# Product five's residual rows in four pieces on ScalarE's queue, gathers behind the last y store, and a ninth tile buffer

**Trace summary.** The page is one execution under the profiler, slowest core; times in us unless marked ns, Lnnn a source line. Parts: engine busy times, 40 slices in busy tenths (PEclk is TensorE's granted clock), DMA queues, the critical chain, the costliest instruction groups (busy, mean ns, idle before and its releaser), DMA issues.

```text
span 1467.1 us, 20350 instructions
## 1 busy us (share of the span) xinstructions
PE 1394.0 (95%) x7300; PEld 738.3 (50%) x7300; DVE 835.7 (57%) x1311; ACT 450.6 (31%) x979; POOL 244.8 (17%) x355
## 2 busy tenths in 40 slices
PE   6999999999999799999999987999999879999997
PEld 4676666666444344444544532444444334444454
DVE  6877766666224423323322269999999356554044
ACT  4766665655200000000000045666666200000011
POOL 1111111111000100000000000111111277774000
PEclk9999999999999999999999999999999989999999
DMA  9999998997999988788777620004443799999962
GB/s 305 388 387 383 356 326 304 336 315 257 363 375 350 371 318 335 307 324 322 298 296 297 239 72 1 15 18 138 132 130 115 247 361 405 374 390 392 351 234 68
DMA packets 115502, 403.26 MB, mean 275 GB/s; under 512 B 10368, under 2 KB 31456, under 8 KB 93920
## 3 DMA queue, kind: packets, MB, share of 16 engines
q1 hardware_dynamic: 76832, 316.43, 58.3%
q0 software_dynamic: 20144, 75.50, 13.5%
q10 hardware_dynamic: 18448, 10.28, 2.3%
HBM read 337.67 MB, written 64.49 MB: 274 GB/s over the span
## 4 chain that ended last, share of the span: by engine, by line
PE 70%; DMA 10%; DVE 9%; issue 7%; ACT 2%; POOL 0%; ACTq 0%; SPq 0%; DVEq 0%; POOLq 0%
PE acc L1133 10%; PE acc L1134 9%; PE acc L1135 9%; PE pt L1197 4%; DMA region<-in_adj 4%; DMA at_scratch<-region 4%; PE pt L1273 3%; PE pt L1274 3%; PE pt L1275 3%; DVE hT L1017 3%; PE pt L1133 3%; PE pt L1134 3%; PE pt L1135 3%; DMA region<-at_scratch 2%; DVE wz_sb L1018 2%
## 5 line engine op out<-in xcount | busy, mean ns | idle before, releaser
L1133 PE MATMUL acc<-region,yop 128*128 128x512 f16 x681 | 259.5, 381 | 16.0 <-DMA region<-at_scratch 15.8
L1197 PE MATMUL pt<-ident,region 128*128 128x128 f32 x1024 | 243.6, 277 | 21.0 <-DMA region<-in_adj 16.2
L1134 PE MATMUL acc<-region,yop 128*128 128x512 f16 x681 | 259.4, 381 | 0.0
L1135 PE MATMUL acc<-region,yop 128*128 128x512 f16 x681 | 259.4, 381 | 0.0
L965 DVE SCALAR_TENSOR_TENSOR region<-pt,region 128x512 f16<-128x512 f32 x200 | 135.3, 687 | 77.3 <-ACT region L627 77.1
L1197 PEld LDWEIGHTS pt<-ident,region 128*128 128x128 f32 x1024 | 146.1, 143 | 63.7 <-DMA region<-in_adj 11.1
L673 ACT ACTIVATE region<-pt 128x512 f32<-128x512 f32 x256 | 132.8, 602 | 109.5 <-PE pt L1280 95.8
L627 ACT ACTIVATE region<-pt 128x512 f16<-128x512 f32 x200 | 117.2, 596 | 108.8 <-PE pt L1197 88.1
L1017 DVE MAX8 hT<-region 128x8 f32<-128x4096 f32 x32 | 141.2, 4411 | 2.4 <-ACT region L673 2.4
L1133 PEld LDWEIGHTS acc<-region,yop 128*128 128x128 f16 x681 | 66.7, 98 | 98.1 <-issue 15.4
L595 ACT ACTIVATE std<-mv,eps_ln 128x4 f32<-128x4 f32 x32 | 9.5, 297 | 335.7 <-DVE mv L799 335.7
(11 more groups left out here) (234 smaller groups left out, 2155.0 us busy)
## 6 DMA issues: line engine op xcount, KB each, us to landing
region<-at_scratch SPq DMA_DIRECT2D x166, 1280.0 KB, 7.7
region<-in_adj SPq DMA_DIRECT2D x64, 1024.0 KB, 9.9
at_scratch<-region POOLq DMA_DIRECT2D x40, 768.0 KB, 7.3
at_scratch<-region POOLq DMA_DIRECT2D x40, 512.0 KB, 7.4
region<-at_scratch SPq DMA_DIRECT2D x76, 256.0 KB, 2.8
x_scratch<-xout ACTq DMA_DIRECT2D x16, 256.0 KB, 12.7
gath_all<-x_scratch POOLq DMA_DIRECT2D x12, 256.0 KB, 4.1
xin<-at_scratch SPq DMA_DIRECT2D x12, 256.0 KB, 2.7
```

The source lines that it names most:

```text
L1133: nc.tensor.matmul(into, y[:, 0, kt, :], high, start=(kt == first_tile), stop=False)
L1134: nc.tensor.matmul(into, y[:, 0, kt, :], low, start=False, stop=False)
L1135: return nc.tensor.matmul(into, y[:, 1, kt, :], high, start=False, stop=(kt == last_tile))
L1197: ins = nc.tensor.transpose(pt[kt % 4][:, t * P:(t + 1) * P], nat[u % 4][:, t, (kt % TPC) * P:(kt % TPC + 1) * P], ident[:, :])
```

**Timings so far.**

| what | value |
|---|---|
| median of 3 runs | 1470.39 us (1467.98 to 1472.66) |
| the profiled execution, own time | 1469.08 us |
| its span | 1467.1 us |
| TensorE busy | 1394.0 us, 95% |
| VectorE busy | 835.7 us, 57% |
| GpSimd busy | 244.8 us, 17% |
| mean DMA rate over the span | 275 GB/s |
| TensorE's wait for `at_scratch` tiles into `acc` columns after 1135 us | 10.4 us, 3 times |
| mean granted clock | 0.988 |

**Reference program.**

```python
x = layernorm(x + adj @ (scale[:, None] * (adj @ (x @ w0))) + bias0)        # products 0 and 1
x = layernorm(x + relu((inv_deg[:, None] * A_prime @ x) @ w1.T + b1))       # product 2, A_prime from adj
z = leaky_relu(lap_mul(adj, x) @ wz + bz, 0.1)                              # product 3
d2 = maximum(sq[:, None] + sq[None, :] - 2.0 * (z @ z.T), 0.0)              # closeness of all pairs of rows
S = where(ranks < 4, exp(-sqrt(d2 + 1e-10) / 2.0), 0.0)                     # the four nearest of each row
x = layernorm(x + lap_mul(S + adj, x) @ w2 + b2)                            # product 4, and a mix of 4 rows
x = layernorm(x + maximum(concat([x, adj @ x], -1) @ w3.T + b3, 0.0))       # product 5
```

**Change tried.** The four residual loads leave GpSimd's program. ScalarE's program issues them instead, in four pieces of two chunks each: the first after `near_full` and before the epilogue of chunk 0, the others after the epilogues of chunks 1, 2 and 3. VectorE adds the bias per piece, directly ahead of the first residual row of the piece. GpSimd's gathers now stand directly behind the last `y` store and its landing. `t_nat` becomes a ninth tile buffer; it is used for tiles up to number 80 of 100, the last 19 rotate over the other eight, and VectorE's mixing, which writes `t_nat`, waits for `tile_used` to reach 81.

```diff
--- before.py
+++ after.py
@@ -40,7 +40,8 @@
 WIDE = 4
 WIDE5 = 6
 REGION_TILES = 5
-TILE_SLOTS = 8
+TILE_SLOTS = 9
+LAST_TILES = 19
 LATE_ORDER = [4, 3, 2, 0, 1]
 NEAR_BANKS = 4
 FIRST_BANKS = 3
@@ -48,6 +49,7 @@
 COPY_ORDER = [0, 1, 2, 3, 7, 4, 5, 6]
 LAST = 5
 X3_BUFFERS = 3
+RES_PIECES = 4
 WIDE_AT = {i: i - 8 for i in range(8, 32)}
 FIRST_NEAR = 5
 SUMS_AHEAD = 4
@@ -73,6 +75,8 @@
     KT = N // P
     NCH = N // CHUNK
     NAT_UNITS = KT // TPC
+    TILES = (KT - KEPT) * WIDE
+    PIECE = NCH // RES_PIECES
     XT_PART = KT // X_PARTS
     UPC = (KT - KEPT) // UNIT
     assert D == P and UPC * UNIT + KEPT == KT and NCH % 2 == 0
@@ -144,7 +148,8 @@
         sqT = gath_all[:, :, :, :].rearrange("p t r f -> p (t r f)").bitcast(BF16)
         tiles = tiles + [held[:, :, :].rearrange("p t f -> p (t f)").bitcast(F16).rearrange("p (h n) -> p h n", h=2)
                          for held in (xin, xout)]
-        tiles = tiles + [region[:, near_end:near_end + tile_elems].rearrange("p (h n) -> p h n", h=2)]
+        tiles = tiles + [region[:, near_end:near_end + tile_elems].rearrange("p (h n) -> p h n", h=2),
+                         t_nat[:, :, :].rearrange("p t f -> p (t f)").bitcast(F16).rearrange("p (h n) -> p h n", h=2)]
         assert len(tiles) == TILE_SLOTS
         ident = sb("ident", [P, P], F32)
         w0_sb, wz_sb = (sb(n, [D, D], F32) for n in ("w0_sb", "wz_sb"))
@@ -246,7 +251,7 @@
         tile_used = sem("tile_used")
         late_loaded_unit = [sem(f"late_loaded_unit{s}") for s in range(UPC)]
         late_used = sem("late_used")
-        res_loaded = sem("res_loaded")
+        res_loaded = [sem(f"res_loaded{q}") for q in range(RES_PIECES)]
         gath_used, x3_used = sem("gath_used"), sem("x3_used")
         x3_loaded = [sem(f"x3_loaded{t}") for t in range(X3_BUFFERS)]
         gath_loaded = [sem(f"gath_loaded{t}") for t in range(TPC)]
@@ -305,6 +310,16 @@
 
         def late_loads(k):
             return LATE_SLOTS[:k + 1].count(LATE_SLOTS[k])
+
+        def tile_slot(n):
+            first_last = TILES - LAST_TILES
+            return n % TILE_SLOTS if n < first_last else (first_last + (n - first_last) % (TILE_SLOTS - 1)) % TILE_SLOTS
+
+        def tile_loads(n):
+            return [tile_slot(b) for b in range(n + 1)].count(tile_slot(n))
+
+        def tile_before(n):
+            return max([b for b in range(n) if tile_slot(b) == tile_slot(n)], default=None)
 
         def each_chunk(eng, body, unrolled=2):
             for c in range(unrolled):
@@ -418,11 +433,11 @@
                     n = (kt - KEPT) * WIDE + c
                     if n == REGION_TILES:
                         sp.wait_ge(zT_read, NCH)
-                    if n >= TILE_SLOTS:
-                        sp.wait_ge(tile_used, n - TILE_SLOTS + 1)
-                    sp.dma_start(tiles[n % TILE_SLOTS].rearrange("p h n -> p (h n)"),
+                    if tile_before(n) is not None:
+                        sp.wait_ge(tile_used, tile_before(n) + 1)
+                    sp.dma_start(tiles[tile_slot(n)].rearrange("p h n -> p (h n)"),
                                  at_dram[c, u, :, k * 2 * CHUNK:(k + 1) * 2 * CHUNK]
-                                 ).then_inc(tile_loaded[n % TILE_SLOTS], 16)
+                                 ).then_inc(tile_loaded[tile_slot(n)], 16)
                 if kt in LATE_AT:
                     sp.wait_ge(near_used, KT - 1 if LATE_AT[kt] == 0 else KT)
                     load_late(LATE_AT[kt])
@@ -542,12 +557,6 @@
                     pool.wait_ge(yop_ready, nth(YOP, "y", g))
                     pool.wait_ge(xT_full, nth(XT, 4, g))
                     load_x2(g + 2)
-
-
-            pool.wait_ge(near_full, KT * NCH)
-            x2_rows = x_dram[2].rearrange("(c t p) f -> p t c f", p=P, t=TPC)
-            for t in range(TPC):
-                pool.dma_start(res_rows(t // 2, 0, NCH)[:, :, t % 2, :], x2_rows[:, t, :, :]).then_inc(res_loaded, 16)
 
 
             pool.wait_ge(near_used, KT)
@@ -743,9 +752,19 @@
                     scale_yw(g)
 
 
+            def load_residual(q):
+                x2_rows = x_dram[2].rearrange("(c t p) f -> p t c f", p=P, t=TPC)[:, :, q * PIECE:(q + 1) * PIECE, :]
+                for t in range(TPC):
+                    act.dma_start(res_rows(t // 2, q * PIECE, PIECE)[:, :, t % 2, :], x2_rows[:, t, :, :]
+                                  ).then_inc(res_loaded[q], 16)
+
             act.wait_ge(xT_ready, nth(XTS, 4, NCH - 1))
+            act.wait_ge(near_full, KT * NCH)
+            load_residual(0)
             for c in range(SUMS_AHEAD):
                 act_epilogue(act, 4, c, None)
+                if 0 < c < RES_PIECES:
+                    load_residual(c)
             for c in range(NCH):
                 act_finish(act, 4, c)
                 if c + SUMS_AHEAD < NCH:
@@ -808,13 +827,15 @@
                 last.then_inc(xout_ready, 1)
                 dve.wait_ge(xout_ready, nth(XIN, p, c))
 
-            def residual_bias():
-                dve.wait_ge(res_loaded, 16 * TPC)
+            def residual_bias(q):
+                dve.wait_ge(res_loaded[q], 16 * TPC)
                 for half in range(2):
-                    held = res_rows(half, 0, NCH).rearrange("p c t f -> p (c t) f")
-                    step(nc.vector.tensor_tensor(held, held, bias[4][:, :].unsqueeze(1).to_broadcast([P, 2 * NCH, D]), ALU.add))
+                    held = res_rows(half, q * PIECE, PIECE).rearrange("p c t f -> p (c t) f")
+                    step(nc.vector.tensor_tensor(held, held, bias[4][:, :].unsqueeze(1).to_broadcast([P, 2 * PIECE, D]), ALU.add))
 
             def residual(c):
+                if c % PIECE == 0:
+                    residual_bias(c // PIECE)
                 dve.wait_ge(nat_full, nth(ALL, 4, c))
                 for t in range(TPC):
                     half, within = divmod(t, TPC // 2)
@@ -1034,10 +1055,9 @@
 
             dve.wait_ge(S_scaled, NCH)
             dve.wait_ge(late_loaded, 16 * LATE_PARAMS)
+            dve.wait_ge(tile_used, TILES - LAST_TILES)
             for c in range(NCH):
                 for t in range(TPC + 1):
-                    if (c, t) == (0, 1):
-                        residual_bias()
                     for ahead in RESIDUAL_AT.get((c, t), []):
                         residual(ahead)
                     if t < TPC:
@@ -1331,8 +1351,8 @@
                         hi, lo = (kept[:, c, kt, h, :] for h in range(2))
                     else:
                         n = (kt - KEPT) * WIDE + c
-                        pe.wait_ge(tile_loaded[n % TILE_SLOTS], 16 * (n // TILE_SLOTS + 1))
-                        hi, lo = (tiles[n % TILE_SLOTS][:, h, :] for h in range(2))
+                        pe.wait_ge(tile_loaded[tile_slot(n)], 16 * tile_loads(n))
+                        hi, lo = (tiles[tile_slot(n)][:, h, :] for h in range(2))
                     last = products(4, late_acc(4, c), kt, hi, lo)
                     if kt == KT - 1:
                         last.then_inc(acc_full, 1)
```

**Forecast.** The prediction took DMA, not TensorE, to limit the stretch at 1150 to 1190 us. Its terms, -4.7 - 0.7 + 1.0 - 1.0 + 0.5, sum to -4.9 us, giving 1465.5 us with a range of 1460.5 to 1471.0 us.

**Effect.** Run time went up by 0.57%.

The kernel with the change takes 1476.99 us in the median (1473.5 to 1482.71), against 1467.92 us of before (1464.58 to 1475.67) in the same comparison, 13 executions each. The ratio is 1.0057 with a 95% interval of 1.0042 to 1.0073: slower, by some 8 to 9 us.

A forecast was written before the change was run, and what follows sets the result against it.

The forecast's parts named there:

- three quarters of the residual taken out of them: At 1150 to 1190 us, 1.57 MB of residual loads move behind the wide tiles: 4.7 us less.
- The ninth buffer: Where the wide tiles run out, one more tile buffer takes one 0.26 MB tile out of the stretch: 0.7 us less.
- Gathers that start 11 us earlier: Some five more 64 KB gathers fall ahead of the last wide tile: 1 us more.
- a clock less low: At the last wide tiles, shorter starvation of TensorE removes part of the low clock: an estimated 1 us less.
- 0.5 us for small stalls: Behind the wide tiles, the moved residual loads fit beside the unit loads and cost only 0.5 us more.
- The strongest way to slower: Late residual pieces on ScalarE's queue stall VectorE, then TensorE, two or three times 5 us: about 1477 us.
- All ways to slower together: The whole kernel becomes slower by over 0.3%, for whatever reason: chance 0.09.

**Why the prediction was wrong.**

The prediction was 1465.5 us with a range of 1460.5 to 1471.0 us. The kernel became slower, 1476.99 us against 1467.92, ratio 1.0057 (1.0042 to 1.0073). Some words first: the wide tiles are the single 256 KB loads for four chunks side by side; the first `hT`, ScalarE's copy of the first finished chunk, marks their end; the last `y` store is GpSimd's last write of the rows that it gathers; the unit loads of 1280 KB are SyncE's, for the chunks behind; the residual is 2.1 MB in four pieces of four 128 KB loads each, the second of them wanted for chunk 2.

The main cause: three of the four residual pieces are asked for behind the wide tiles, on ScalarE's queue, while unit loads are under way. The second piece, wanted by VectorE for chunk 2, is complete only 24.7 us after its issue; VectorE waits 17.2 us, and TensorE, whose next projection needs the bank that VectorE has not read, 13.4 us. With the three pieces left out the span was 15.1 us shorter than that of the changed kernel, and the kernel took 1459.83 us, ratio 0.9934 to the one before. With all four pieces issued at once, early, so with the bytes of the changed kernel, it took 1466.04 us, ratio 0.9969, and had no such wait.

Step by step:

- The wide tiles are limited by DMA, and three quarters of the residual taken out of them are worth 4.7 us. Right: between the kernel that issues all pieces at once and the changed one, the first `hT` of product four moved by 4.5 us against the last `y` store, which is good to about 1 us.
- The ninth buffer gives 0.7 us. Neither borne out nor refuted: alone it moved the first `hT` by 1.2 us, no more than such distances differ between traces, and the kernel's time can't be told from no change (ratio 0.9992, 0.9975 to 1.0009).
- Gathers that start 11 us earlier take back 1 us; a clock less low gives 1 us. The gathers started 7.6 us behind the last `y` store in place of 16.0, 8.4 us earlier and not 11, because GpSimd then waited 6.8 us for that store to land; and as the wide tiles ended earlier too, 12 gathers were issued ahead of the first `hT`, as many as before. So no run shows the 1 us. The granted clock of 1170 to 1190 us rose from 0.61 to 0.83; what that gave by itself is not shown. Of the total of 7.7 us by which the first `hT` came earlier, 4.5 belong to the moved pieces and 1.2 to the ninth buffer by these traces; 2.0 us of gain remain for gathers, clock and the other queue of the residual together, where the prediction had nothing. These were not taken apart.
- Little of the moved loads comes back, 0.5 us for small stalls. This is the step that failed. It was argued from the slack of the unit loads, and these did keep up: behind the wide tiles, from 1180 to 1400 us, TensorE never waited for one. What was not looked at is the moved loads' own consumer: the second piece was wanted 7.5 us after its issue, at 1190.1 us, when VectorE had mixed the last tile of chunk 0. Bytes that fit into the total were not there when wanted. In place of 0.5 us this cost 15.1 us: 13.4 us of wait, and 1.7 us of slower work behind it. The granted clock was 0.50, the lower of the two levels (1.2 GHz), from 1200 to 1212 us, after TensorE had stopped at 1196.6 us, and the first projection behind the wait took 2.05 us where its like takes 0.89, and the three matmuls behind it 0.34 to 0.43 us each where 0.22 is usual.
- The strongest way to slower was named with its mechanism and with about 1477 us: a 256 KB store on ScalarE's queue had landed only after 19.6 us in this traffic, so late pieces would hold VectorE and then TensorE. That is what happened, in one stall of 13.4 us instead of two or three of 5 us, and beside a gain that was larger than forecast, so that the number agrees is partly luck. All ways to slower together had been given a chance of 0.09. The 19.6 us were no outlier: seven such stores on this queue in the trace of the kernel before took 10.3 to 19.9 us, 15.9 us in the median. The 10.3 us that were used in the sum belong to SyncE's queue with large packets.

The balance from the last `y` store to the end: -7.7 us until the first `hT`, and +15.2 us from there to the end (294.9 us in place of 279.7), make the +7.5 us that were measured. With all pieces at once the second stretch took 279.6 us, with three left out 279.8 us.

Why the queue is slow: when SyncE's and ScalarE's queues both had work waiting they moved packet for packet, 351 and 352 in 10 us in the kernel with the first two pieces early, its residual in packets of 0.5 KB, and 313 and 313 with the same bytes in packets of 1.9 KB, while SyncE's packets held 9.1 to 9.2 KB. The Trainium skill, "DMA: Bandwidth & Descriptors", section "Queues, rings and completion order", says that each DMA engine goes round the queues which have work for it and switches only at the end of a packet; the two equal counts agree. Larger packets on the same queue, in half as many loads, brought the second piece from 24.7 to 13.7 us and the kernel from a ratio of 1.0057 to 1.0013 (0.9995 to 1.0032). What remains there is the backlog of the queue, shown by a store that landed after 26.6 us. The 13.7 us fit the counts: no packet of this queue moved in the first 3.2 us after the issue, and 512 KB in packets of 1.85 KB at 31 packets a microsecond are 9 us, together some 12 to 13 us, an estimate from these rows. In the changed kernel the queue had moved 636 packets of the second piece's 1024 rows of 0.5 KB until 1204 us, 21.4 us after the issue; the rest came within 3.3 us once SyncE's loads had ended.

ScalarE held in its own issue is a second effect of the same cause. In the changed kernel it delayed the `hT` of chunk 3 by 15.4 us; with the third and fourth piece issued behind this `hT` the kernel stayed at 1477.0 us, as VectorE's wait was as long. With the second piece issued early the holding became the limit by itself: ScalarE was held for 11.8 us, TensorE waited 8.5 us, and the kernel took 1475.13 us, ratio 1.0042. GpSimd's queue was no way out either: with the three pieces issued there the second piece came in 11.9 us (2.7 KB a packet on that queue, gathers included), but a gather behind them landed only after 15.3 us, TensorE waited 8.9 us, and the ratio was 1.0033 (1.0019 to 1.0047).

**What to carry to other kernels.**

A load that is moved out of a busy stretch must be costed against the moment at which its own consumer wants it, on the queue that carries it; that the total bytes fit says nothing of that. Beside a stream of large packets a queue of small ones gets its share by packets, so such loads are best issued early, by an engine that has nothing to do meanwhile, which here gave 0.3%; a layout with more bytes in a packet took the loss away here and gave no gain. Both together were not tried. If a trace has rows that measure this queue in this traffic, they outweigh a median from another queue.

**What the runs showed of the hardware.**

- Between two hardware queues with work waiting, turns went packet for packet: 313 against 313 and 351 against 352 in 10 us. GpSimd's queue, with residual loads and gathers in it, stood at 317 beside SyncE's 346. A packet of the residual held 0.5 KB on ScalarE's queue; on GpSimd's queue the same rows of before, in the form of 512 KB loads, had gone in packets of 3.7 KB (1.31 MB in 350 packets, from 1162 to 1168 us).
- ScalarE can be held while it issues loads. In the changed kernel four loads of 128 KB and a fifth 5 us later took it 0.4 to 0.6 us each, the next three 4.7, 7.0 and 3.7 us; with sixteen loads in a row the last fourteen took 21.9 us, and only the time at which this happened made it cost nothing. With six loads of 256 KB in larger packets it was not held.
- A residual load of 128 KB landed 3.9 to 6.2 us after its issue at 1152 us, beside single tiles in packets of 1.8 KB (1.43 MB in 786 packets), and 12.2 to 23.1 us after it at 1183 us, beside unit loads.
